# Thirty-three unread matmuls in two waits of TensorE ahead of the first main unit of a graph-attention kernel

### Which function is being tuned?

```python
h = x @ W                                     # x (8192,128), W (128,128)
e = leaky_relu((h @ a[:128])[:, None] + (h @ a[128:])[None, :], 0.2)
valid = (adj > 0) & (h.sum(axis=1) != 0)[None, :]     # adj (8192,8192) int32
att = where(valid, softmax(where(valid, e, -1e9), axis=1), 0)
L = valid.sum(axis=1)
attention = where(att >= 1e-4, att, 0) * L[:, None]
attention = where((att.max(axis=1) > 1e-4)[:, None], attention, 0)
out = layernorm(x + elu(h + attention @ h))
```

### What does the change do?

Two helpers issue matmuls that multiply a 128x128 piece of WS with a 128x256 piece of WS (bf16) into the first 256 columns of bank acc1. Nothing reads these results. `busy_until_threshold` runs between the transposes of the sums and the threshold: three matmuls, then two after each of VectorE's steps 1 to 8. `busy_until_masks` runs between h group 12 and the first main unit: six matmuls, four after the first `above_ready`, four after the first `cut_both`. That is 19 and 14 matmuls.

```diff
+            def keep_busy(times):
+
+                for _ in range(times):
+                    nc.tensor.matmul(acc1[:, 0:256], WS[:, 0:2].rearrange("p c m -> p (c m)"),
+                                     WS[:, 0:4].rearrange("p c m -> p (c m)"), start=True, stop=True)
+
+            def busy_until_threshold():
+                keep_busy(3)
+                for step in range(1, ROW_STEPS):
+                    pe.wait_ge(row_step, step)
+                    keep_busy(2)
+
+            def busy_until_masks():
+                keep_busy(6)
+                pe.wait_ge(above_ready, 1)
+                keep_busy(4)
+                pe.wait_ge(cut_both, 1)
+                keep_busy(4)
...
             sums_to_rows(0)
+            busy_until_threshold()
             threshold(0)
             group_h(11)
             group_h(12)
+            busy_until_masks()
             main(0, 0, 0)
```

### Where does the old version spend its time?

One profiled execution on the slowest core, in us unless ns is written; L12 is line 12 of the kernel. 1 busy time (PEld: TensorE's weight loads), 2 busy tenths in 40 slices (PEclk: granted clock), 3 DMA queues, 4 the chain that ended last, 5 costly groups with the idle time before them and its releaser, 6 DMA issues.

```text
span 205.6 us, 4748 instructions; the slowest of 8 cores (203.1 to 205.6 us)
## 1 busy us (share of the span) xinstructions
PE 169.2 (82%) x1752; PEld 138.1 (67%) x1752; DVE 174.1 (85%) x406; ACT 176.2 (86%) x492; POOL 12.2 (6%) x29
## 2 busy tenths in 40 slices
PE   1587604939635999999999999999999999999970
PEld 0124403837435678889888878888878888888860
DVE  0289999999999999959999999999999645758864
ACT  2039999999999999959999999999999879999511
POOL 7000100000000000000000000000000000110513
PEclk9999965885965599999999999999999999999995
DMA  2999966866989984987566789583550000000010
GB/s 58 313 316 306 346 185 263 293 222 234 309 273 303 306 265 169 352 275 239 182 244 223 252 295 268 214 293 118 204 209 3 0 5 0 13 3 13 26 29 26
DMA packets 8550, 39.29 MB, mean 191 GB/s; under 512 B 976, under 2 KB 3408, under 8 KB 4432
## 3 DMA queue, kind: packets, MB, share of 16 engines
q1 hardware_dynamic: 8528, 39.00, 57.5%
HBM read 38.47 MB, written 0.52 MB: 190 GB/s over the span
## 4 chain that ended last, share of the span: by engine, by line
PE 69%; ACT 17%; DVE 5%; issue 3%; DMA 3%; SPq 0%; POOLq 0%; POOL 0%; DVEq 0%; ACTq 0%
PE acc L458 56%; ACT C L601 9%; ACT WBD L628 6%; PE stat L406 6%; PE acc L387 5%; DMA xT_all<-xT 3%; DVE C L825 2%; PE stat L466 1%; DVE T L812 1%; PE rows L437 1%; PE rows L374 1%; DVE tab L815 0%; DVE V L807 0%; PE acc L426 0%; POOLq L87 0%
## 5 line engine op out<-in xcount | busy, mean ns | idle before, releaser
L458 PE MATMUL acc<-WBD,T 128*128 128x256 bf16 x512 | 114.5, 275 | 0.0
L614 ACT ACTIVATE above<-rows,tab 128x256 fp8e4<-128x256 f32 x256 | 102.3, 795 | 1.6 <-PE rows L437 1.6
L458 PE MATMUL acc<-WBD,C 128*128 128x256 bf16 x256 | 58.3, 278 | 2.1 <-issue 2.1
L458 PE MATMUL acc<-WBD,xT_all 128*128 128x256 bf16 x256 | 56.3, 273 | 0.0
L458 PEld LDWEIGHTS acc<-WBD,T 128*128 128x128 fp8e5 x512 | 50.5, 99 | 5.9
L807 DVE TENSOR_SCALAR V<-adj 128x2048 uint8<-128x2048 int32 x32 | 39.1, 1231 | 0.0
L387 PE MATMUL acc<-W_sb,xT_all 128*128 128x128 f32 x128 | 23.4, 346 | 13.8 <-ACT WBD L628 13.8
L601 ACT ACTIVATE C<-rows,tab 128x512 fp8e4<-128x512 f32 x40 | 24.2, 813 | 11.7 <-PE rows L365 11.5
L387 PEld LDWEIGHTS acc<-W_sb,xT_all 128*128 128x128 f32 x128 | 20.7, 249 | 17.5 <-issue 16.3
L628 ACT ACTIVATE WBD<-acc,DB 128x128 f32<-128x128 f32 x104 | 30.3, 632 | 0.5 <-PE acc L387 0.5
L458 PEld LDWEIGHTS acc<-WBD,C 128*128 128x128 fp8e5 x256 | 25.4, 99 | 7.4 <-issue 4.2
(11 more groups left out here) (95 smaller groups left out, 144.0 us busy)
## 6 DMA issues: line engine op xcount, KB each, us to landing
adj<-adj SPq DMA_DIRECT2D x32, 1024.0 KB, 7.3
xT_all<-xT SPq DMA_DIRECT2D x8, 512.0 KB, 10.2
xN<-x SPq DMA_DIRECT2D x1, 512.0 KB, 12.4
out<-xN SPq DMA_DIRECT2D x8, 64.0 KB, 1.5
accS<-WT SPq DMA_DIRECT2D x1, 64.0 KB, 2.0
W_sb<-W SPq DMA_DIRECT2D x1, 64.0 KB, 5.6
id_sb<-ident SPq DMA_DIRECT2D x1, 64.0 KB, 13.2
a_sb<-a_cols SPq DMA_DIRECT2D x1, 1.0 KB, 3.3
```

What stands on the lines that cost most here:

```text
L458: last = nc.tensor.matmul(acc_of(j)[:, side * 2 * F:(side + 1) * 2 * F], masks[:, i, t * P:(t + 1) * P].bitcast(fp8e5), moving[:, c, side, :],
L614: last = nc.scalar.activation(by_chunk(above[:, k % NA], k)[:, i, :].bitcast(fp8), thr[n][:, 0:BLOCKS[n]], ACT.Relu, scale=-BIG, bias=tab[ ...
```

### How fast was the old version?

| | before |
|---|---|
| median time | 207.24 us |
| profiled execution | 207.52 us, span of its slowest core (core 6) 205.6 us |
| spans of the 8 cores | 203.1 to 205.6 us |
| PE busy, instructions | 169.2 us (82%), 1752 |
| DVE busy | 174.1 us (85%) |
| ACT busy | 176.2 us (86%) |
| mean granted TensorE clock by core | 0.906 to 0.939 |
| chain of waits by engine | PE 69%, ACT 17%, DVE 5% |

### Faster or slower?

Change in run time: -0.44%.

The kernel became faster, by less than its trace suggests. With 20 runs of each the median is 206.32 us (204.89 to 207.82) against 207.38 us (206.23 to 208.7); the ratio is 0.9956, with a 95% interval of 0.9937 to 0.9974, that is 0.9 us (the medians themselves differ by 1.1 us). The profiled execution took 204.89 us, 2.63 us less than that of before, and happens to be the lowest of its 20; the other 19 took 205.46 us or more.

The account below looks back on a forecast made before the run. TensorE was taken as the last engine from the first main unit to 199 us. Full clock there gains 1.6 to 2.8 us by core, less 0.1; taking 1.6 us gave 205.6 us, range 204.7 to 207.0.

Parts of the forecast that it names:

- The first main unit's start is set by ScalarE and VectorE: At 66.13 us, ScalarE's tests and VectorE's cuts set the start; the change can't bring it forward much, only the clock behind it.
- What half clock costs: Sixteen main matmuls take 3.57 us at half clock, 1.85 at full; core 6 gains at most 2.8 us, core 0 1.6.
- The gain lasts to the end: VectorE's 2.59 us and ScalarE's 2.2 us waits shrink, later masks move forward; 1.6 to 2.8 us by core, less 0.1, kept.
- One core loses its clock in the holes of the second gap and sets the time: About 1.5 us without work stays between six and four matmuls; a core losing its clock there sets the time, so 1.6 us.
- The fall of the clock in the first gap is what to prevent: TensorE idles 3.5 us ahead of the threshold; core 6's clock falls there at about 58.1 us, returning only at 71.8 us.
- The risk on the other side: Filling doesn't hold the clock; last 14 matmuls take 3.0 us of a 2.07 us gap: 0.9 us slower, 208.1 us; slower 0.08.

### Why was the prediction right, and where a step of it was not?

The measured cause: unread matmuls keep TensorE's granted clock at full speed (2.4 GHz instead of 1.2) through the first main unit. TensorE has two gaps ahead of that unit: the first is its wait for VectorE ahead of the threshold, the second its wait for the masks. In the profile of before, all 8 cores have lost the clock by 1.2 us behind the start of that unit and need 138.3 to 139.5 us from its first matmul to the end; with the change seven need 136.9 us. The same 33 instructions moving 16 columns instead of 256 gave a ratio of 1.0005 (0.9981 to 1.0029), so it is their work and not the instructions or their waits that counts.

- *The first main unit's start is set by ScalarE and VectorE.* Right. It follows VectorE's first lower cut by 0.10 us on every core before and after. The kernel with only the first gap filled finished the work ahead of it 1.6 us sooner (2.04 us for two h groups instead of 3.62) and merely waited longer.
- *What half clock costs.* Right: the forecast was 1.6 to 2.8 us by core, and the rest of the core became 1.4 to 2.6 us shorter where the clock held. By the Trainium skill, page "TensorE: Matmul & The Clock Gate", section "Part 1: The HAM clock gate", the array runs at 1.2 or at 2.4 GHz, so a busy stretch at the lower one loses half its length. The trace agrees: core 4 with the change was at half clock from its first main matmul at 64.65 to about 67.8 us, half of which is an estimate of 1.6 us, and took 1.55 us more for the rest than its neighbours.
- *The gain lasts to the end.* Right. VectorE's wait for the second block's transposes, 2.59 us on core 6 before, vanished on seven cores, and the 1.4 to 2.6 us are still there at the end of the cores, 130 us later; on core 6, where 2.8 us had been forecast, they are 2.6 us. On the one core that lost its clock, 1.46 us of that wait are left.
- *One core loses its clock in the holes of the second gap and sets the time.* The mechanism was named, with one hole of about 1.5 us, but it was mis-sized, and this is the step that put the forecast at 1.6 us where 0.9 us was measured (ratio 0.9956). It is not now and then a core that keeps part of the loss: about one core in five ends late, at 204.3 us or more, 31 of 160 (in a trace such a core needs 1.6 us more), and with 8 cores that is nearly every execution, 18 of 20. Spans are 202.9 us at the median core and 204.5 us at the typical slowest. With the holes filled (31 matmuls in the second gap instead of 14) all cores need 136.9 us, 1 of 48 is late, and the ratio is 0.9883 (0.9856 to 0.9911).
- *The fall of the clock in the first gap is what to prevent.* The forecast built on this, since core 6's clock is seen to fall at 58.1 us there. It does not carry. On three of the 8 cores before, the clock had come back by the start of the second gap and was lost again right behind it. Filling only the first gap gave 1.0014 (0.9986 to 1.0042); filling only the second gave 0.9896 (0.9849 to 0.9942) and on another chip 0.9905 (0.9874 to 0.9936), where the full change on that same chip gave 0.9958 (0.9928 to 0.9988). The two fillings work against each other: a full clock in the h groups between them makes them 1.6 us shorter, and by that the second gap longer, so that its 14 matmuls, themselves twice as fast, leave holes of 1.04, 0.56 and 0.37 us. With the second gap filled alone the hole of 1.04 us is gone, and the largest that is left is 0.58 us. Whether it also helps that the clock has only just come back then, no run separates; with both gaps filled and no holes the clock held too.
- *The risk on the other side*, that 14 matmuls at half clock delay the main unit by 0.9 us, was too dark: with the first gap empty they did run partly at half clock, and the largest delay of a main unit in two profiles was 0.25 us. The clock came back before the main unit on every core.

The measured 0.9 us is thus less than the mean core gained. Where both kernels ran on one chip, the mean core span fell by 1.2 us (204.65 to 203.48 us) and the median of the slowest core's span by 0.75 us (205.85 to 205.1 us). That late cores in the timed executions without a trace lost their clock in the second gap is inferred from the three cores on which a trace shows it and from their near disappearance with the filling without holes. A core can also be late by a late start: with the 16-column matmuls one core began its main unit at 68.49 us and ended at 207.0 us. Why the first main unit starts anywhere from 64.65 to 68.49 us by core stays open; no run here varied the clock ahead of 56 us.

### What carries over to other kernels?

When filler work is to hold a clock, put it directly ahead of the stretch on the critical path, and judge it by the holes that are left between fillers, not by their number. A stretch that becomes faster ahead of a wait only lengthens the wait, and can lose the clock for what follows. With several cores, look at how many of them in how many executions show the gain: a profile in which one core in eight lost the gain can be the luckiest of twenty.

### What did the runs show of the hardware?

- The clock can fall without any long idle stretch: core 4 with the change dropped in the window 64 to 65 us (mean 0.69, then 0.50), when TensorE had at no time been idle for more than 1.04 us since 60.64 us, but was busy only 0.50 and 0.44 us of the two microseconds before. Seven cores with the same instructions kept it. It can also fall when TensorE is busy again: on core 4 of the kernel before the first main unit started at 64.65 us at full clock, 0.11 us from one matmul to the next, and the clock fell at about 65.8 us, after ten of them. By the Trainium skill, page "TensorE: Matmul & The Clock Gate", section "Part 1: The HAM clock gate", the accounting of activity runs freely and does not begin with the kernel, so the point of a change depends on how the work falls against it. That would explain why one core fell and seven did not; no run here shows it.
- A matmul whose result is never read costs like any other: 31 of them moving 256 columns took 3.95 us, 0.13 us each, and 16 main matmuls, which move 256 columns too, 1.85 us at full (0.12 us each) and 3.57 us at half clock.
- The profiles show no cost of the filling to the other engines: VectorE is busy 174.1 us in both and ScalarE 176.2 and 176.1 us, and the cut that releases the first main unit ended at 64.55 to 66.11 us with the change and at 64.54 to 66.78 us without.
